# First experts: the shares times the second biases on GpSimd from broadcast bias rows, not on TensorE

**Profile.** The page is one execution under the profiler, slowest core; times in us unless marked ns, Lnnn a source line. Parts: engine busy times, 40 slices in busy tenths (PEclk is TensorE's granted clock), DMA queues, the critical chain, the costliest instruction groups (busy, mean ns, idle before and its releaser), DMA issues. The chain is left out here.

```text
span 1036.7 us, 32680 instructions
## 1 busy us (share of the span) xinstructions
PE 865.5 (83%) x13774; PEld 621.9 (60%) x13774; DVE 606.2 (58%) x2123; ACT 417.7 (40%) x710; POOL 232.7 (22%) x281
## 2 busy tenths in 40 slices
PE   4888678775999999999978887887888895897885
PEld 2555366664777777776655555655566674755654
DVE  3786667675466656565666676667777773500024
ACT  2444444441544455444333444435333342353331
POOL 2250201101011100110213223022344333300065
PEclk9999989896999999999988998989888896999997
DMA  8899711111300000000443342000100002123234
GB/s 296 325 365 358 282 44 43 47 47 59 116 1 1 1 1 2 1 1 1 135 133 104 95 134 80 9 15 15 25 29 27 27 25 72 41 77 107 71 84 90
DMA packets 47569, 87.68 MB, mean 85 GB/s; under 512 B 5696, under 2 KB 27456, under 8 KB 46912
## 3 DMA queue, kind: packets, MB, share of 16 engines
q1 hardware_dynamic: 44352, 79.30, 23.4%
q0 software_dynamic: 3072, 6.30, 2.3%
HBM read 70.10 MB, written 8.65 MB: 76 GB/s over the span
## 5 line engine op out<-in xcount | busy, mean ns | idle before, releaser
L1429 PEld LDWEIGHTS bank<-ew,area 128*128 128x128 f32 x1024 | 124.5, 192 | 30.4 <-issue 30.4
L1598 DVE SCALAR_TENSOR_TENSOR X<-bank,f_share,X 128x128 f32<-128x128 f32 x256 | 72.0, 344 | 99.5 <-PE bank L1429 99.5
L1418 PE MATMUL bank<-area,ew 128*128 128x512 f32 x256 | 125.5, 615 | 4.6 <-PEq L2771 4.6
L1497 ACT ACTIVATE area<-bank,small 128x512 f32<-128x512 f32 x128 | 87.2, 687 | 102.9 <-PE bank L1418 102.2
L1429 PE MATMUL bank<-ew,area 128*128 128x128 f32 x1024 | 124.7, 275 | 0.0
L213 POOL TENSOR_SCALAR variance<-moments 128x4 f32<-128x4 f32 x48 | 11.5, 239 | 494.8 <-DVE moments L192 477.8
L513 PE MATMUL bank<-KX,qT 32*32 32x128 f32 x2048 | 79.8, 298 | 4.9 <-issue 4.8
L551 ACT ACTIVATE S<-S 128x512 f32<-128x512 f32 x64 | 40.5, 632 | 84.7 <-DVE S L536 84.7
L513 PEld LDWEIGHTS bank<-KX,qT 32*32 32x32 f32 x2048 | 63.4, 117 | 16.5 <-issue 12.5
L2566 ACT ACTIVATE QX<-bank,small 128x512 f32<-128x512 f32 x64 | 43.5, 687 | 64.1 <-PE bank L2502 62.7
L1418 PEld LDWEIGHTS bank<-area,ew 128*128 128x128 f32 x256 | 45.3, 197 | 40.1 <-issue 39.1
(11 more groups left out here) (208 smaller groups left out, 1683.1 us busy)
## 6 DMA issues: line engine op xcount, KB each, us to landing
keysT<-ctxT_dram SPq DMA_DIRECT2D x64, 514.0 KB, 5.5
area<-ctxN_dram SPq DMA_DIRECT2D x32, 512.0 KB, 6.0
VX<-V SPq DMA_DIRECT2D x64, 72.0 KB
area<-g_w_dram SPq DMA_DIRECT2D x16, 256.0 KB, 3.5
area<-lastkeys_dram SPq DMA_DIRECT2D x8, 256.0 KB, 7.8
ew<-f_w_dram SPq DMA_DIRECT2D x2, 1024.0 KB, 12.9
QX<-qT SPq DMA_DIRECT2D x32, 64.0 KB, 2.0
rowspace_dram<-zeros SPq DMA_DIRECT2D x8, 256.0 KB, 2.9
```

The costliest lines, as they stand in the source:

```text
L1418: nc.tensor.matmul(bank[2 + 2 * (e % 2) + f][:, :], ew1[:, at:at + P], zT2[:, s, :], start=True, stop=True).then_inc(up_ready[f], 1)
L1429: mm = nc.tensor.matmul(bank[6 + k][:, t * D:(t + 1) * D], hidden[:, e % 4, f, t * P:(t + 1) * P], ew2[:, at:at + D], start=(f == 0), stop ...
L1497: nc.scalar.activation(hidden[:, e % 4, f, :], bank[2 + 2 * (e % 2) + f][:, :], ACT.Gelu, bias=W("f_b1")[:, 2 * e + f:2 * e + f + 1]).then ...
L1598: ins = nc.vector.scalar_tensor_tensor(out=x_tile(g, t), in0=bank[6 + k][:, t * D:(t + 1) * D], scalar=share[:, s, t, e:e + 1], in1=x_tile ...
```

**Starting point.**

| | before |
|---|---|
| median of 3 runs (lowest to highest) | 1048.86 us (1040.64 to 1055.84) |
| the profiled execution, its own time | 1038.52 us |
| its span in the profile | 1036.7 us |
| mean granted TensorE clock | 0.929 of full speed |
| PE (TensorE matmul) busy | 865.5 us, 83% |
| DVE (VectorE) busy | 606.2 us, 58% |
| ACT (ScalarE) busy | 417.7 us, 40% |
| POOL (GpSimd) busy | 232.7 us, 22% |

**Task.**

```python
x = x + _L0_xattn_ref(_layernorm(x), ctx_1024, ...)
x = x + _L0_attn_ref(_layernorm(x), ...)
x = x + _L0_ffn_ref(_layernorm(x), ...)      # the stage of the change
x = x + _L1_xattn_ref(_layernorm(x), ctx_1024, ...)
x = x + _L1_attn_ref(_layernorm(x), ...)
x = x + _L1_ffn_ref(_layernorm(x), ...)

def _L0_ffn_ref(x, ln_g, ln_b, rW, rb, W1, b1, W2, b2):      # E = 8 experts, H = 128, HF = 256
    z = _layernorm(x, ln_g, ln_b)
    probs = jax.nn.softmax(jnp.einsum('bth,he->bte', z, rW) + rb, axis=-1)
    topv, topi = jax.lax.top_k(probs, 2)
    mask = jnp.sum(jax.nn.one_hot(topi, E) * topv[..., None], axis=-2)
    w = mask / jnp.maximum(jnp.sum(mask, axis=-1, keepdims=True), 1e-08)
    hid = jax.nn.gelu(jnp.einsum('bth,ehf->btef', z, W1) + b1, approximate=False)
    outs = jnp.einsum('btef,efh->bteh', hid, W2) + b2
    return x + jnp.sum(outs * w[..., None], axis=2)
```

**Change tried.** The transposes of the shares, their copy and the bias matmuls are gone, and with them the semaphores `shareT_*` and `bias_ready`. The eight bias rows are loaded once, broadcast to all 128 partitions (`eb2`, 512 KB). For each group GpSimd makes eight products (bias row times share, over 512 columns) and seven additions into `shared_bias`. VectorE adds `shared_bias` to `X` one turn later, after `mix` of expert 0 of the next group; for the last group it does so after the last `mix`. The wait of `route` is now on `low_ready`. On GpSimd the products of group g come behind the `front` of group g + 1; in the last turn they come behind the first of two opening parts of the next stage, whose list was split: `layernorm_rstd(pool, norm0, ...)` first, the rest (`layernorm_rstd` of the second norm, the first gathers, the third norm) behind the products.

```diff
@@ load of the weights
                     sp.dma_start(ew2[:, :], a["f_w2"][:, :]).then_inc(weights_loaded, 16)
+                    sp.dma_start(eb2[:, :], a["f_b2"][:, :]).then_inc(bias_loaded, 16)
@@ experts_0
-            shareT = area2[1][0:E0, GT:2 * GT]
+            shared_bias = area2[1][:, GT:2 * GT].rearrange("p (t d) -> p t d", t=TPG)
+            scaled = sb("scaled", [P, 2, TPG, D])
@@ TensorE
-                def transpose_shares(g, s):
-                    pe.wait_ge(share_ready, g + 1)
-                    for t in range(TPG):
-                        mm = nc.tensor.transpose(bank[1][0:E0, t * P:(t + 1) * P], share[:, s, t, :], C("ident"))
-                    mm.then_inc(shareT_ready, 1)
-
-                def bias(g):
-                    pe.wait_ge(shareT_copied, g + 1)
-                    for t in range(TPG):
-                        mm = nc.tensor.matmul(bank[1][:, t * D:(t + 1) * D], shareT[:, t * P:(t + 1) * P],
-                                              W("f_b2")[0:E0, :], start=True, stop=True)
-                    mm.then_inc(bias_ready, 1)
...
                         down(g, e)
-                        if e == 1:
-                            bias(g)
...
-                            if e == 7:
-                                transpose_shares(g + 1, 1 - s)
@@ ScalarE
-                def copy_shareT(g):
-                    act.wait_ge(shareT_ready, g + 1)
-
-                    act.wait_ge(bias_ready, g)
-                    nc.scalar.copy(shareT[:, :], bank[1][0:E0, :]).then_inc(shareT_copied, 1)
@@ VectorE
                 def add_bias(g):
-                    dve.wait_ge(bias_ready, g + 1)
-
-                    dve.wait_ge(down_used[1], E0 // 2 * g + 1)
-                    nc.vector.tensor_tensor(x_group(g), x_group(g), bank[1][:, :].rearrange("p (t d) -> p t d", d=D),
-                                            ALU.add).then_inc(bias_used, 1)
+                    dve.wait_ge(bias_added, (E0 - 1) * (g + 1))
+
+                    dve.wait_ge(down_used[1], E0 // 2 * (g + 1))
+                    nc.vector.tensor_tensor(x_group(g), x_group(g), shared_bias[:, :, :], ALU.add).then_inc(bias_used, 1)
...
                     for e in range(E0):
                         mix(g, s, e)
-                        if e == 1:
+                        if e == 0 and not is_first(g):
+                            add_bias(g - 1)
+                        if e == E0 - 1 and not more:
                             add_bias(g)
@@ GpSimd
+                def scale(g, s, e):
+
+                    if e >= 3:
+                        pool.wait_ge(bias_added, (E0 - 1) * g + e - 2)
+                    nc.gpsimd.tensor_tensor(shared_bias[:, :, :] if e == 0 else scaled[:, e % 2, :, :],
+                                            eb2[:, e * D:(e + 1) * D].unsqueeze(1).to_broadcast([P, TPG, D]),
+                                            share[:, s, :, e:e + 1].to_broadcast([P, TPG, D]), ALU.mult
+                                            ).then_inc(bias_scaled, 1)
+
+                def add(g, e):
+
+                    pool.wait_ge(bias_scaled, E0 * g + e + 1)
+                    if e >= 2:
+                        pool.wait_ge(bias_added, (E0 - 1) * g + e - 1)
+                    nc.gpsimd.tensor_tensor(shared_bias[:, :, :], shared_bias[:, :, :], scaled[:, e % 2, :, :], ALU.add
+                                            ).then_inc(bias_added, 1)
+
+                def bias(g, s):
+
+                    pool.wait_ge(share_ready, g + 1)
+                    pool.wait_ge(bias_used, g)
+                    pool.wait_ge(bias_added, (E0 - 1) * g)
+                    for e in range(E0):
+                        scale(g, s, e)
+                        if e >= 2:
+                            add(g, e - 1)
+                    add(g, E0 - 1)
...
+                def turn(g, s, more, after):
+                    if more:
+                        front(g + 1)
+                    else:
+                        part_of(after, 0)
+                    bias(g, s)
+
                 def go(after):
-                    turns(lambda g, s, more, ahead: front(g + 1) if more else None, lambda g: None)
-                    for part in after:
-                        part()
+                    pool.wait_ge(bias_loaded, 16)
+                    turns(lambda g, s, more, ahead: turn(g, s, more, after), lambda g: None)
+                    part_of(after, 1)
@@ cross_attention_1, GpSimd
                 def begin():
-                    layernorm_rstd(pool, norm0, 1e-5)
                     layernorm_rstd(pool, norm0 + 1, 1e-5)
                     gather(0)
                     layernorm_rstd(pool, norm0 + 2, 1e-5)
...
-                return [begin], go
+                return [lambda: layernorm_rstd(pool, norm0, 1e-5), begin], go
```

More of the change, by code:

```diff
@@ L62 @@
     ("a_w", 256), ("a_bq", 1), ("a_bk", 1), ("a_wv", 128), ("a_bvh", 32), ("a_wo", 128), ("a_bo", 128),
-    ("f_g", 1), ("f_b", 1), ("f_rw", 8), ("f_rb", 8), ("f_b1", 16), ("f_b2", 128),
+    ("f_g", 1), ("f_b", 1), ("f_rw", 8), ("f_rb", 8), ("f_b1", 16),
     ("y_wqT", 128), ("y_wkrepT", 128), ("y_wvT", 8), ("y_wcT", 128),
@@ L120, in build @@
         ew2 = sb("ew2", [P, E0 * 2 * D])
+        eb2 = sb("eb2", [P, E0 * D])
         def C(name):
@@ L140, in build @@
         weights_loaded = sem("weights_loaded")
+        bias_loaded = sem("bias_loaded")
         first_keys_loaded = sem("first_keys_loaded")
@@ L1348, in experts_0 @@
             route_ready, low_ready, exp_done = sem("route_ready"), sem("low_ready"), sem("exp_done")
-            share_ready, shareT_ready, shareT_copied = sem("share_ready"), sem("shareT_ready"), sem("shareT_copied")
-            bias_ready, bias_used = sem("bias_ready"), sem("bias_used")
+            share_ready = sem("share_ready")
+            bias_scaled, bias_added, bias_used = sem("bias_scaled"), sem("bias_added"), sem("bias_used")
+            scaled = sb("scaled", [P, 2, TPG, D])
             up_ready = [sem(f"up_ready{f}") for f in range(2)]
@@ L1355, in experts_0 @@
             front_steps = sem("front_steps")
-            stage.zT_copied, stage.residual_added, stage.bias_used = zT_copied, residual_added, bias_used
+            stage.zT_copied, stage.residual_added, stage.low_ready = zT_copied, residual_added, low_ready
             stage.gelu_done, stage.down_used = gelu_done, down_used
@@ L1387, in route @@
                     pe.wait_ge(zT_copied, g + 1)
-                    pe.wait_ge(bias_used, g)
+                    pe.wait_ge(low_ready, g)
                     for t in range(TPG):
@@ L1466, in go @@
                     up(0, 0, 1)
-                    transpose_shares(0, 0)
                     turns(lambda g, s, more, ahead: turn(g, s, more, ahead, after), lambda g: part_of(after, E0))
@@ L1502, in turn @@
                         gelu(g, e)
-                        if e == 1:
-                            copy_shareT(g)
                         if more:
@@ L1594, in mix @@
                         dve.wait_ge(down_used[1 - k], E0 // 2 * g + (e - 1) // 2 + 1)
-                    if e == 2:
-                        dve.wait_ge(bias_used, g + 1)
                     for t in range(TPG):
@@ L1757, in scores @@
                     if g == 0 and t == 1:
-                        pe.wait_ge(before.bias_used, GROUPS)
+                        pe.wait_ge(before.low_ready, GROUPS)
                     if g == 1 and t > 0:
@@ L2844, in weights @@
     put("f_b1", v["L0_ffn_b1"].reshape(E0, 2, P).transpose(2, 0, 1).reshape(P, 16))
-    put("f_b2", v["L0_ffn_b2"])
     put("y_wqT", v["L1_xattn_Wq"].T)
@@ L2884 @@
         "f_w1": np.ascontiguousarray(v["L0_ffn_W1"].transpose(1, 0, 2)).reshape(D, E0 * F0),
+        "f_b2": np.ascontiguousarray(np.broadcast_to(v["L0_ffn_b2"].reshape(1, E0 * D), (P, E0 * D))),
         "f_w2": np.ascontiguousarray(v["L0_ffn_W2"].reshape(E0, 2, P, D).transpose(2, 0, 1, 3)).reshape(P, E0 * 2 * D),
```

**Estimate beforehand.** The prediction took TensorE to bound the kernel in the middle groups of the first experts. It summed 1048.9 - 12 (TensorE's work removed) + 9 (last group) to about 1046 us, with a range of 1034 to 1066.

**Effect.** Change in run time: +3.4%.

| | before | changed |
|---|---|---|
| median (lowest to highest), 6 runs each | 1048.43 us (1040.64 to 1055.84) | 1081.94 us (1071.39 to 1086.37) |
| ratio to before, 95% interval | | 1.034, 1.0295 to 1.0389 |
| span of the profiled execution | 1036.7 us | 1069.6 us |

A forecast was written before the change was run, and what follows sets the result against it.

The forecast's parts named there:

- operations which fit into one engine's idle time are free in the middle groups: Middle groups: GpSimd's operations fit into its idle time, about 22 us, with little to spare; the additions come in time.
- TensorE's part: Middle groups, TensorE: removing four transposes and the bias matmuls saves 1.5 us a group, 12 us over eight groups.
- GpSimd's own time: GpSimd, each group: 15 operations of 128x512 at 1.35 us each, 20 us a group.
- The rival of the prediction: GpSimd's loop: products take 1.7 us each, 33.2 us against a group of 31.1; about 1078 us; slower by over 2%: 0.08.
- the last group: Last group: next stage's second norm waits behind GpSimd's products, VectorE stalls from 491.00 to 504.5 us, giving back about 9 us.

**Why the prediction was wrong.**

The prediction said: TensorE sheds 12 us, the 15 GpSimd operations of a group fit into GpSimd's idle time, and a norm queued behind them in the last group gives back 9 us; sum 1046 us. The kernel took 1081.94 us against 1048.43, a ratio of 1.034 (1.0295 to 1.0389). Ratios given below are to runs of the kernel before taken beside each kernel, with a median of 1043.62 us.

**The main cause: GpSimd's products hold VectorE, and VectorE holds TensorE.** Each normalisation of the second norm (a `tensor_scalar` from SBUF to SBUF) took a median of 1083 ns in the changed kernel and 335 ns before, because it stood for one whole GpSimd instruction. The four of a group took 4.30 us, against 2.06 us with the products left out. TensorE waited 3.08 us for them and then ran with a mean granted clock of 0.57 in the next 4 us. With the products and VectorE's addition of their sum left out, a group took 29.81 us; with the products put back, and nothing using them, 33.73 us; in the changed kernel 34.34 us. That last figure is 29.81, plus 2.86 us of longer wait (3.08 less 0.22), plus 1.67 us; the 1.67 agrees with what two groups with the same 2.47 us wait differed by, 32.05 us at clock 1.00 and 33.75 at 0.62. Over the seven groups the products, with VectorE's addition, cost 25.15 us (232.78 against 207.63), and the same hold cost about another 9 us in the last group, as told below.

**Step that failed: that operations which fit into one engine's idle time are free in the middle groups.** The prediction put the products' cost there at nothing. It counted GpSimd's slack and not whom its work disturbs, and thought of shared memory only as something that slows GpSimd. GpSimd was not slowed (1.27 us for the same addition in both kernels); VectorE was. The trace of before already held the sign: the four normalisations beside the one residual addition took 1.80 us, the first four of the group, with GpSimd idle, 1.10. The page "SBUF — State Buffer" of the Trainium skill, section "Who interferes with whom", says that a VectorE instruction in a two-port mode, or with two SBUF inputs against a GpSimd instruction that reads SBUF, contends with GpSimd for one shared pair of ports, and that the one that issues second blocks while the other's instruction holds the pair; it counts `tensor_scalar` among the operations that can enter such a mode. This case's traces agree: `tensor_scalar` from SBUF to SBUF was held (335 to 1083 ns), so was `tensor_tensor` with two SBUF inputs (0.19 to 0.87 and 1.15 us when the products overlapped the choice of experts), while the reduction (186 ns) and the `mix` with one input in PSUM (1.11 us for four) kept their times. With GpSimd's instructions cut in two, a held normalisation took 651 ns and the four 3.00 us.

**Step that held in kind, with luck in its total: TensorE's part.** The removal of the transposes and the bias matmuls was put at 1.5 us a group, 12 us in all. With the products left out, a group fell from 31.07 to 29.81 us, 1.26 and not 1.5, and the seven groups by 8.0 us. The whole stage fell by 11.9 us, but 1.7 of these lie in the last group, where TensorE after the same wait of 2.24 us ran at a granted clock of 0.56 in the kernel before and 1.00 in this one. The work taken away was thus worth nearer 10 us than 12. The kernel without products took 1033.24 us, a ratio of 0.989 (0.983 to 0.9948).

**Step that held: GpSimd's own time.** It was put at 20 us a group at 1.35 us an operation. A product took 1.05 us and an addition 1.27, in all about 17.5 us, and GpSimd still stood idle 9.10 us before the next norm. The rival of the prediction, products of 1.7 us each that make GpSimd's loop the bound, did not come about; that its 1078 us lies near the measured time is chance. Starting the products later, with the same work, made the kernel faster (1057.74 us, ratio 1.016, 1.0088 to 1.0232), which a full queue would not do.

**Step that was right in kind, too large by itself, and not alone: the last group.** The norm behind the products was forecast to keep VectorE from 491.0 to 504.5 us, 13.5 us, and to give back 9 us. It did stall VectorE, for 7.99 us. Measured against the kernel without products, the last part of the stage, from the last residual addition to the next stage's first logits, is 15.2 us longer (79.63 against 64.40). The starts of its matmuls on TensorE in both kernels split these:

| stretch of the last part | longer by |
|---|---|
| up to the wait for the next stage's first norm; the last group's own second norm is held in it | 3.76 us |
| the wait for that first norm, whose four normalisations took 3.35 us beside the products and not 1.10, with VectorE's moved addition ahead of them (wait of 5.09 against 2.24 us) | 2.85 us |
| from its transposes to the query matmuls, at a lower clock (6.27 against 3.99 us) | 2.28 us |
| from there to the scores that wait 3.53 us for the search, behind the stalled second norm | 3.59 us |
| from those scores to the next transposes, at a lower clock (7.71 against 4.61 us) | 3.10 us |
| the rest | -0.35 us |

So the norm's place in the queue cost 6.7 us, not 9, and the hold that the prediction had left out, with VectorE's addition, another 8.9. A run agrees in kind: with the products started behind the second norm in the middle groups, moving the next stage's norm ahead of the last group's products took that part from 77.41 to 69.37 us, 8.0 us, of which 3.4 came from the first norm's normalisations, no longer held (1.11 against 3.34 us for the four), and the kernel to 1048.91 us, a ratio of 1.006 (1.0021 to 1.0098).

**What stays open.** The stage explains 28.5 us of the 32.9 between the two spans. The other 4.7 us lie in later, unchanged code, with a granted clock of 0.88 against 0.91 in the stretch that follows (0.2 us ahead of the stage go the other way); whether that belongs to the change or to the two executions was not settled. The stretch after the stage was 1.4 us longer than before with the products left out, and also when they were kept but started later, and 9.8 us longer in the one trace with the products put back and unused, taken from that kernel's slowest execution.

**What to carry to other kernels.**

Before moving work to an idle GpSimd, list the VectorE instructions that will run beside it. Cost at one whole GpSimd instruction each one like those that were held here, a `tensor_scalar` from SBUF to SBUF or a `tensor_tensor` with two inputs in SBUF: here 335 ns became 1083. A stream of long back-to-back GpSimd instructions is the costly shape. Place it beside VectorE work like that which kept its time here (the `mix` that reads PSUM, the reduction, the norm's statistics), or cut it shorter. And where an engine's queue is in order, look at what stands behind the new work in the last turn, when the next stage's parts are mixed in: the norm left behind the products there cost 6.7 us.

**What the runs showed of the hardware.**

- VectorE's held instructions and GpSimd's alternate. In the group at 403 us each held `tensor_scalar` started 0.04 to 0.06 us behind a GpSimd instruction and ended about 0.1 us behind the start of the next one, so the first of the four took 1.29 us beside the residual addition, and each of the others somewhat over 1.0 us beside a product.
- A wait of TensorE can cost more than its length. After waits of 2.47 us the granted clock of the next 4.5 us was 1.00 in some groups and 0.62 in others, worth 1.7 us a group; after one wait of 2.24 us in two kernels it was 0.56 and 1.00 over 3.9 us, worth 1.7 us as well. After waits of 1.03 us in the kernel with the late start the groups kept one length, 31.41 to 31.43 us.
- Not every VectorE instruction that reads SBUF was held: the four `BATCH_NORM_STATS2` of a norm took 0.86 us beside the products in the last group and 0.86 us in the kernel before.
- On GpSimd a product of two operands that were both broadcast took 1.05 us over 128x512, less than an addition of two plain ones, 1.27 us.
